# Layer 2 on the vector engine: the next group's preparation steps between an item's scans and its product with C

## The diff under test

On DVE, `item` is split: its last part, the product with C, becomes a function `weigh`. In `body`, for each k: item's products with B and scans, then the late steps of k, then the early steps of k + 1, then `weigh` of k. The early steps of k = 0 don't exist. Every other engine's program is unchanged. The og addition at k = 4 now follows the early steps of k = 4, as they are issued in turn k = 3.

```diff
@@ vector, item
                 nc.vector.tensor_tensor_scan(hs[:, b, h, :], da[:, b, h, :], dbu(k)[h],
                                              state[:, k, h:h + 1], ALU.mult, ALU.add).then_inc(scanned, 1)
-            if tail(g):
-                return
-
+
+        def weigh(g, par, k):
+
+            m = K * (g - 2) + k
+            b = k % 2
             dve.wait_ge(scanned, H * (m + 1))
             dve.wait_ge(c_here, m + 1)
             after(dve, y_added, m - 1)
@@ vector, body
-                if prep_in(g):
-                    prep(g, par, k, False)
                 if items_in(g):
                     item(g, par, k)
                 if prep_in(g):
                     prep(g, par, k, True)
+                if prep_in(g) and k + 1 < K:
+                    prep(g, par, k + 1, False)
+                if items_in(g) and not tail(g):
+                    weigh(g, par, k)
```

## The program it belongs to

```python
h = relu(layernorm(x)); x = x + weights(adj) @ (h @ W + B)          # layer 1
h = relu(layernorm(x)); x = x + layer_1_gnn(h, adj, ...)            # layer 2
# inside layer 2
h = relu(adj @ x @ gcn_w + gcn_b);  h = norm(h) * ln_g + ln_b
xc, z = split(h @ w_in)                       # 256 channels each
u  = silu(conv over 4 rows of xc)
dt = softplus((u @ w_xp)[:, :8] @ w_dt + b_dt);  B, C = 16 states each
hst = exp(dt * A) * hst + dt * B * u          # for every row, channel and state
y   = hst @ C + u * D_skip
out = (y * silu(z)) @ w_out
```

## Baseline

| | us |
|---|---|
| median of 3 runs | 3407.25 |
| lowest, highest | 3406.0, 3409.21 |
| the profiled execution | 3405.94 |
| its span | 3404.2 |
| first scan of group 2 (layer 2) | at 1657.4 |
| first scan of group 16 (tail) | at 3232.4 |

### Profiler output for the unedited kernel

One profiled execution on the slowest core, in us unless ns is written; L12 is line 12 of the kernel. 1 busy time (PEld: TensorE's weight loads), 2 busy tenths in 40 slices (PEclk: granted clock), 3 DMA queues, 4 the chain that ended last, 5 costly groups with the idle time before them and its releaser, 6 DMA issues.

```text
span 3404.2 us, 44525 instructions
## 1 busy us (share of the span) xinstructions
PE 3169.0 (93%) x14016; PEld 1886.0 (55%) x14016; DVE 2960.2 (87%) x2872; ACT 2524.2 (74%) x2988; POOL 867.5 (25%) x604
## 2 busy tenths in 40 slices
PE   4999999999999999999999999999999999999975
PEld 4665555555555555556555555555555555555432
DVE  7888888888888888811699999999999999999998
ACT  5899999999999999944566566656565566556643
POOL 5300000000000000000244444444444444444455
PEclk9999999999999999999999999999999999999978
DMA  6566666666666666646555455545555555555300
GB/s 214 163 204 202 192 199 195 203 191 196 198 199 195 193 195 199 202 149 188 173 151 155 146 159 154 162 147 158 149 166 147 157 150 161 155 151 158 101 7 10
DMA packets 310914, 561.18 MB, mean 165 GB/s; under 512 B 12105, under 2 KB 46418, under 8 KB 310738
## 3 DMA queue, kind: packets, MB, share of 16 engines
q1 hardware_dynamic: 310738, 559.07, 55.3%
HBM read 550.64 MB, written 8.39 MB: 164 GB/s over the span
## 4 chain that ended last, share of the span: by engine, by line
issue 31%; PE 29%; ACT 16%; POOL 12%; DVE 10%; SPq 1%; DMA 1%; DVEq 0%; ACTq 0%; POOLq 0%
PE ps_layer L469 13%; POOL y L770 10%; ACT edge L268 7%; ACT edge L274 7%; PE ps_layer L457 5%; PE ps_layer L1125 5%; PE ps_layer L1111 3%; DVE hs L1064 3%; ACT edge L260 2%; DVE conv L991 1%; DVE hc L1072 1%; DVE adj_slot L336 1%; DVE ps_layer L1057 1%; DVE xc L1034 1%; POOL whole L781 1%
## 5 line engine op out<-in xcount | busy, mean ns | idle before, releaser
L934 ACT ACTIVATE whole<-ps_layer 128x512 f32<-128x512 f32 x1024 | 555.8, 594 | 637.7 <-PE ps_layer L1111 637.0
L1125 PE MATMUL ps_layer<-whole,h 128*128 128x512 f32 x2048 | 973.7, 598 | 0.0
L469 PE MATMUL ps_layer<-edge,msg 128*128 128x512 f32 x2048 | 938.3, 602 | 34.7 <-DVE yt L348 33.3
L770 POOL TENSOR_TENSOR y<-y,hc 128x1024 f32<-128x1024 f32 x224 | 578.4, 2582 | 881.5 <-DVE hc L1072 881.5
L342 DVE SCALAR_TENSOR_TENSOR edge<-edge 128x2048 f32<-128x2048 f32 x256 | 598.2, 2337 | 154.9 <-ACT edge L274 154.7
L1064 DVE TENSOR_TENSOR_SCAN hs<-da,state,ps_layer 128x512 f32<-128x512 f32 x512 | 626.2, 1265 | 4.0 <-ACT da L918 3.4
L469 PEld LDWEIGHTS ps_layer<-edge,msg 128*128 128x128 f32 x2048 | 375.5, 193 | 419.1 <-issue 417.6
L336 DVE SCALAR_TENSOR_TENSOR adj_slot<-adj_slot 128x2048 f32<-128x2048 f32 x256 | 589.8, 2304 | 19.4 <-DMA adj_slot<-in_adj_dram 18.2
L1111 PEld LDWEIGHTS ps_layer<-ident,adj_slot 128*128 128x128 f32 x4096 | 484.0, 142 | 211.9 <-issue 185.0
L457 PEld LDWEIGHTS ps_layer<-ident,adj_slot 128*128 128x128 f32 x4096 | 468.5, 143 | 179.4 <-issue 86.8
L268 ACT ACTIVATE edge<-ps_layer 128x1024 f32<-128x1024 f32 x512 | 514.3, 1096 | 41.5 <-PE ps_layer L457 40.7
(11 more groups left out here) (106 smaller groups left out, 1871.0 us busy)
## 6 DMA issues: line engine op xcount, KB each, us to landing
adj_slot<-in_adj_dram SPq DMA_DIRECT2D x512, 1024.0 KB, 5.3
x_both<-in_x_dram SPq DMA_DIRECT2D x16, 256.0 KB, 6.2
out_dram<-x_both SPq DMA_DIRECT2D x16, 256.0 KB, 6.2
og<-out_dram SPq DMA_DIRECT2D x16, 256.0 KB, 6.2
out_dram<-og SPq DMA_DIRECT2D x16, 256.0 KB, 6.0
b_bc<-in_L_gnn_B_dram SPq DMA_DIRECT2D x1, 512.0 KB, 15.8
w_in_sb<-in_L_gnn_w_in_dram SPq DMA_DIRECT2D x1, 256.0 KB
w_out_sb<-in_L_gnn_w_out_dram SPq DMA_DIRECT2D x1, 128.0 KB
```

What stands on the lines that cost most here:

```text
L469: ins = nc.tensor.matmul(acc, msg[:, j, :], edge[:, k % EDGES, b * GR:(b + 1) * GR], start=(j == 0), stop=(j == N // P - 1))
L770: nc.gpsimd.tensor_tensor(v, v, hc[:, k % 2], ALU.add).then_inc(y_added, 1)
L934: nc.scalar.activation(whole[:, k % 2, b, :], bank(b % 2), ACT.Identity).then_inc(kept, 1)
L1125: ins = nc.tensor.matmul(acc, h2[:, j, :], whole[:, k % 2, b, :], start=first, stop=last)
```

## On the chip

Faster: a run takes 2.9% less time than it did.

| | before | after |
|---|---|---|
| median, us | 3407.93 (4 runs) | 3309.6 (4 runs, 3308.16 to 3312.78) |
| the profiled execution, us | 3405.94 | 3308.16 |
| first scan of group 2 to first scan of group 16, us | 1575.0 | 1476.4 |

The ratio after to before is 0.971, with a 95% interval of 0.970 to 0.973: 2.9% faster, 98 us. The forecast was 3319 us within 3284 to 3352. The stretch with both preparation and items has become 98.6 us shorter, and the rest of the program has changed by less than 1 us, so the whole gain is in the 14 groups: 7.0 us each, where 6.2 had been forecast.

The account below looks back on a forecast made before the run. The prediction took DVE to set the pace, with PE close behind. Relief 9.1 less order 1.3 and waits 1.6 gave 6.2 us a group, times 14 = 87 us: 3405.9 - 87 = 3319 us, 8-in-10 range 3284 to 3352.

Parts of the forecast that it names:

- The forecast's case: Main case: DVE gains 6.2 us a group over 14 groups, giving 3319 us, own range 3305 to 3330, chance 0.55.
- relief of the stretched steps: On DVE, preparation steps held by POOL's addition behind hc fall to their free durations: 9.1 us a group gained.
- order at nine places: On DVE, changed neighbours of hc at nine moved steps cost 0.14 us each: 1.3 us a group lost.
- uncovered waits: On DVE, moved steps are reached 1.2 us earlier, before some inputs are ready: 1.6 us a group lost, 1.0 to 2.7.
- The four groups: DVE instructions L78, L96, L991 and L1034, predicted to save 1.35, 1.79, 3.95 and 2.04 us a group.
- steps 3, 4 and 7: DVE's early preparation steps at k = 3, 4, 7, predicted to wait 0.9, 0.9 and 1.0 us for inputs.
- Does PE allow it: Check of PE's own work, 102.9 to 105.1 us a group, against DVE's forecast 106.3: nearly level, lag made up.
- rival with PE as the bound: PE's lag in the first eight items isn't made good: gain 3.1 to 4.8 us a group, 3339 to 3363 us, chance 0.21.
- Full relief: Rival: PE's clock stays at 2.4 GHz and waits are met; 7.8 or 9.1 us a group, 3279 to 3297 us, chance 0.17.
- No relief: Rival: DVE's long steps have another reason than POOL and stay long; 3424 us, up to 3462, chance 0.05.

Follow-up runs that it names:

- e4: Kernel before, with only four hardly stretched steps (u, dtu, early steps of 11 and 12) moved ahead of hc: 3405.25 us against 3404.8, ratio 1.000.
- e1: Kernel before, order unchanged, POOL's addition y += hc cut to 32 of 512 rows in each half: 3293.3 us, ratio 0.967.
- e2: Changed kernel with POOL's addition cut to 32 of 512 rows in each half: 3309.2 us, ratio 0.972.
- e3: Kernel before, with only the two convolutions (early steps of 7 and 8) moved ahead of hc: 3354.0 us, ratio 0.984.
- e7: Changed kernel with the early steps of k = 3, 4 and 7 put between the two scans of item k: 3309.8 us, ratio 0.972.
- e11: Changed kernel with the bias added by one matmul of 512 columns in place of four of 128, nothing left out: 3279.0 us, ratio 0.962.
- e10: Changed kernel without PE's four bias matmuls L1137 (gcn_b left out): 3273.6 us, ratio 0.961.
- e12: Kernel before, in its old order, without PE's four bias matmuls (gcn_b left out): 3399.8 us, ratio 0.998.
- e9: Changed kernel with the second tap of each convolution on DVE cut to 32 of 512 rows: 3296.6 us, ratio 0.967.
- e8: Kernel with early steps between the products with B and the first scan, 1.3 us behind hc, late steps ahead of hc: 3362.1 us, ratio 0.987 to the kernel before.

## Review

### Why the prediction was right, and where it missed

The forecast's case happened, 9 us better than its number, and inside its range. Term by term, for one group:

| term | predicted, us | measured, us | from |
|---|---|---|---|
| relief of the stretched steps | 9.1 | 9.4 | DVE's busy time, 1515.4 - 1383.4 = 132.0 us in 14 groups |
| order at nine places | -1.3 | about -0.6 | the rest of DVE's idle time, grown by 7.7 us in 14 groups, most of it in front of hc; e4: no cost at four places |
| uncovered waits | -1.6 | -1.8 | idle time of L965, L987, L96, L977, grown by 25.7 us in 14 groups |
| sum | 6.2 | 7.0 | 98.6 / 14 |

- **Relief: right, and its cause shown.** The four groups give 9.0 us by their busy times, L1022 0.1, and many small differences the rest. Contention with POOL was read from the coincidence of ends in the earlier trace rows. e1 takes POOL's work away without moving anything and gets the same free prices; e2 shows that none of it is left in the new order.
- **Order: the term that was mis-sized.** The prediction counted 0.14 us a place, 1.3 us a group, from what follows hc directly. DVE's idle time grew by 33.4 us in all, and outside the four places of the waits by 7.7 us, 0.6 us a group. The prediction counted in full that the product with B now waits for the end of hc; the row of L1057 shows that its idle time stayed as it was (32.9 us before, 32.5 after), and that of hc grew by 9.6 us. e4 has a ratio of 1.000 where the term asked for 1.002. This term is worth some 10 us of the 12 by which the stretch did better than the sum's 87 us; the relief gave 4 more and the waits took 3.
- **Waits: size right, and the reason deeper than stated.** The places had 0.6, 0.3 and 0.8 us where 0.9, 0.9 and 1.0 was the upper bound. That steps 3, 4 and 7 would be reached before their inputs is what the idle times show. But the prediction took the inputs' times as the kernel before had them, though it let PE fall 2 to 4 us behind in these items. e3 shows no wait at L987 if only the convolutions are moved, e7 covers the waits again and gains nothing, and e11 removes them with an edit on PE alone: it is PE's lag that is handed on, of its matmuls and of its clock.
- **Does PE allow it: right that the two would be nearly level.** The prediction put PE's own work between 102.9 and 105.1 us a group. After the change PE is busy 1459.4 / 14 = 104.2 of 105.5 us. The pair e10 and e12 shows the shift: one edit of PE is worth 6 us before and 36 after. That is a part of the rival with PE as the bound, and it fits e1, which stopped 14 us short of the full relief with PE busy all but 6.5 us of the stretch. As a price, this rival's 3339 to 3363 us did not come: DVE waits for no broadcast in the 14 groups, and PE still pauses 12.6 us for scans there, so it makes up its lag in each group. By e9, DVE's work still counts beside PE's.
- **Full relief** (3279 to 3297) did not come by this change alone. e11 reaches its range with one more edit.
- **No relief** is excluded by e1.
- One observation of the prediction was too narrow: it named steps that read two tensors of SBUF as those held by POOL, and took the one-tensor step to be free of it. e8 shows that L987 and L1033 are held too, when POOL is first, and L1022, a cast with one operand, was held by 0.1 us in the kernel before. For the change's sum this made little difference, as in both orders L987 and L1033 start ahead of POOL or when it is done.

What stays open: how much of e11's 31 us is matmul time and how much is the clock. Read in pieces of 3 us, the stretch of the changed kernel has five dips of the granted clock, and by PE's busy time times the missing share they cost PE 8.6 us in all; one of them:

```profile
2088.00:2091.00 3.00, 3.00 (x14) 2.36 (x14) 2.55 (x3) 1.43 (x3) 1.33 (x2) 0.64 0.00 0
2091.00:2094.00 3.00, 3.00 (x13) 1.66 (x13) 2.45 (x12) 0.58 (x2) 0.00 (x0) 0.79 0.78 230
```

The stretches of e10 and e11 have none. So of the 24.6 us by which e11's stretch is shorter, 11 are matmuls, at most about 9 the clock, and some 5 stay unexplained; for e10's 29.4 us, the 23 of matmuls and the 9 of the clock would be enough. These are estimates; no run in the new order took the matmuls away and left the dips.

### What to carry to other kernels

Where a step of VectorE releases GpSimd, look at what VectorE does next: where both then worked on SBUF in these traces, whoever started second was held until the other's instruction was over, and it showed as a duration that varies with place (L991: 752 ns or 2734), not as a wait. Put work that reads a PSUM operand behind the release, and the contending steps ahead of it, far enough behind the release before that the other engine is done: half way was worth 44 us and the whole way 98. Once such a relief is won, ask again who the bound is: 23 us of PE's matmuls were worth 6 us before the change and 36 after it, the steadier clock included.

### What the runs showed of the hardware that was not expected

- A tensor_scalar with one SBUF tensor (f32, SBUF to SBUF) is held by POOL's addition as a two-tensor step is: 686 ns became 1657 and 541 became 1276 when POOL had started first (e8). A cast from f32 to bf16 with one operand (L1022) took 521 ns in the kernel before, and 417 with the thin addition (e1).
- POOL pays too when it is second: its addition took 3.27 us in place of 2.36, and its longest is 2.39 after the change.
- Four pairs of narrow matmuls, with one row of weights (L1137 of before), stand right in front of the stretch in which the granted clock fell to 0.71. The kernel before has 13 dips in the stretch of the 14 groups: eight at these pairs, and five at pauses of PE of 2.4 to 3.3 us. In the changed kernel all five dips begin within the last of the pairs or right behind it, and nine groups have the same pairs and no dip. Without them in the new order, or with one wide one in their place, there is no dip (e10, e11). But they are not the only cause: the old order without them (e12) has the clock at 0.98 as before, with 19 dips, every one at a pause of PE of 2.3 to 3.4 us, here one of 2.84 us in front of it:

```profile
2384.78 0.39 PE L1183 MATMUL ps_layer<-bcs,pick 96*128 96x512 bf16 x1 [2.84 <-DVE hs L1064]
```

```profile
2386.00:2389.00 3.00, 3.00 (x11) 2.19 (x10) 2.87 (x4) 2.03 (x5) 1.77 (x1) 0.55 0.00 0
```

And e1, which has the narrow matmuls and hardly any waits of PE, has four dips and a mean of 1.00. What makes the clock dip in one group and not in the next is not shown.
